# Products of zeros on TensorE at the end of self attention and at the start of cross attention

## The diff under test

`zero_products` issues products of the 128 by 128 float32 tile of zeros with itself. Six of them go behind self attention's last values, into a bank of scores whose exponentials are taken. Eight more go behind the four that clear the bank of sums `po` at the start of cross attention, and one behind each of the twenty-one pieces of `before`, all into `po`, which holds zeros until the first values.

```diff
+    def zero_products(bank, times):
+
+        for n in range(times):
+            nc.tensor.matmul(bank[:, 0:P], zeros[:], zeros[:], start=True, stop=True)
...
                             values(i - 1)
                         for item in thirds[i][2]:
                             side_item(item)
+                        if i == len(steps):
+                            zero_products(ps[:, 0], 6)
...
                             for n in range(C // P):
                                 nc.tensor.matmul(po[:, n * P:(n + 1) * P], zeros[:], zeros[:], start=True, stop=True)
 
+                            zero_products(po, 2 * C // P)
+
                             def side_item(item):
...
                             for item in before:
                                 side_item(item)
+                                if item[0] == "piece":
+                                    zero_products(po, 1)
```

## The computation

```python
x = _layernorm(x + attn(x))             # causal self attention, rotary positions
x = _layernorm(x + xattn(x, ctx_1024))  # the stages around the change
x = _layernorm(x + ffn(x))              # 8 experts, top 2

def _L0_xattn_ref(q, kv, Wq, Wkv, Wc):
    qp = jnp.einsum('bld,ed->ble', q, Wq)
    scores = jnp.einsum('bld,bmd->blm', qp, kv)
    idx = jnp.argmax(scores, axis=-1)
    mem = jnp.take_along_axis(kv, idx[..., None], axis=1)
    mkv = jnp.einsum('bld,ed->ble', mem, Wkv)
    mk, mv = jnp.split(mkv, 2, axis=-1)
    qh = qp.reshape(b, l, h, dh).transpose(0, 2, 1, 3)
    logits = jnp.einsum('bhld,bmd->bhlm', qh, mk) * scale
    attn = jax.nn.softmax(logits, axis=-1)
    out = jnp.einsum('bhlm,bmd->bhld', attn, mv)
```

## Where the time went without the edit

| | us |
|---|---|
| time, median of 3 launches | 1168.49 (1166.35 to 1168.73) |
| the profiled execution's own time | 1165.02 |
| its span | 1163.3 |
| TensorE matmul busy in the span | 1024.2 (88%) |
| VectorE busy | 867.1 (75%) |
| ScalarE busy | 590.6 (51%) |
| GpSimd busy | 285.5 (25%) |
| mean granted TensorE clock | 0.938 of full |
| granted clock, 685 to 704 us | 0.53 |

### Its profile

One profiled execution on the slowest core, in us unless ns is written; L12 is line 12 of the kernel. 1 busy time (PEld: TensorE's weight loads), 2 busy tenths in 40 slices (PEclk: granted clock), 3 DMA queues, 4 the chain that ended last, 5 costly groups with the idle time before them and its releaser, 6 DMA issues. The chain is left out here.

```text
span 1163.3 us, 17821 instructions
## 1 busy us (share of the span) xinstructions
PE 1024.2 (88%) x6184; PEld 505.4 (43%) x6184; DVE 867.1 (75%) x1770; ACT 590.6 (51%) x819; POOL 285.5 (25%) x268
## 2 busy tenths in 40 slices
PE   7858999999999999999889879989899868879990
PEld 3423333333333333216778632332323216768880
DVE  4977989988888888504789969979788824755554
ACT  1323565566666666684644315755556542423432
POOL 6742211101114230002310047402020111242222
PEclk9978999999999999999989959999989887999995
DMA  5885050053001000000101024302010001242216
GB/s 192 283 247 111 1 109 2 1 95 101 2 1 55 14 1 1 1 1 32 55 28 40 1 92 130 103 15 65 28 61 25 27 22 47 65 147 74 74 55 221
DMA packets 68889, 76.33 MB, mean 66 GB/s; under 512 B 8828, under 2 KB 62972, under 8 KB 68796
## 3 DMA queue, kind: packets, MB, share of 16 engines
q1 hardware_dynamic: 63276, 63.68, 19.7%
q0 software_dynamic: 3408, 9.34, 2.3%
q10 hardware_dynamic: 2112, 2.10, 0.6%
HBM read 45.37 MB, written 29.15 MB: 64 GB/s over the span
## 5 line engine op out<-in xcount | busy, mean ns | idle before, releaser
L607 DVE TENSOR_REDUCE piece_max<-self_banks 128x1 f32<-128x512 f32 (+3 forms) x640 | 349.0, 604 | 48.9 <-PE self_banks L472 30.9
L554 ACT ACTIVATE early<-self_banks 128x1024 f32<-128x1024 f32 (+3 forms) x320 | 273.6, 895 | 171.6 <-PE self_banks L490 169.8
L1695 DVE TENSOR_REDUCE cross_piece_max<-banks 128x1 f32<-128x512 f32 x256 | 164.0, 683 | 32.3 <-PE banks L1585 31.0
L1667 ACT ACTIVATE cross_probs<-banks 128x1024 f32<-128x1024 f32 x128 | 126.5, 1022 | 100.3 <-PE banks L1608 98.3
L500 PE MATMUL self_banks<-early,V 128*17 128x512 f32 (+3 forms) x1280 | 149.5, 539 | 1.8 <-ACT early L554 1.6
L429 POOL TENSOR_SCALAR_AFFINE_SELECT early<-early 128x512 f32<-128x512 f32 x64 | 40.6, 634 | 359.5 <-ACT early L554 359.2
L1585 PE MATMUL banks<-kx_few,stackx 97*128 97x512 bf16 x256 | 97.6, 421 | 17.3 <-DVE cross_piece_max L1695 8.7
L472 PE MATMUL self_banks<-late 96*128 96x512 bf16 (+3 forms) x256 | 82.4, 343 | 2.2 <-DVE piece_max L607 1.4
L1608 PE MATMUL banks<-stackx,kx_few 99*128 99x512 bf16 x256 | 80.4, 399 | 0.7 <-DMA stackx<-cross_shift 0.6
L1585 PEld LDWEIGHTS banks<-kx_few,stackx 97*128 97x128 bf16 x256 | 25.6, 101 | 109.9 <-DVE cross_piece_max L1695 57.7
L1617 PE MATMUL banks<-cross_probs,vx_few 128*17 128x512 f32 x512 | 71.8, 634 | 0.4 <-ACT cross_probs L1667 0.4
(11 more groups left out here) (325 smaller groups left out, 1842.5 us busy)
## 6 DMA issues: line engine op xcount, KB each, us to landing
stackx<-xparts SPq DMA_DIRECT2D x96, 64.0 KB, 2.3
xin<-sent SPq DMA_DIRECT2D x39, 129.0 KB, 2.0
late<-kparts SPq DMA_DIRECT2D x3, 1536.0 KB, 16.6
qparts<-late SPq DMA_DIRECT2D x8, 384.0 KB, 3.2
kparts<-late SPq DMA_DIRECT2D x8, 384.0 KB, 4.6
late<-qparts SPq DMA_DIRECT2D x2, 1536.0 KB, 9.8
xparts<-xparts_sb SPq DMA_DIRECT2D x8, 384.0 KB, 2.7
o_tok<-in_w SPq DMA_DIRECT2D x4, 768.0 KB, 5.4
```

The costliest lines, as they stand in the source:

```text
L554: nc.scalar.activation(probs[:, i % 3, 2 * pair:2 * pair + 2, st["off"]:C], ps[:, 2 * pair:2 * pair + 2, st["off"]:C], ACT.Exp, scale=SCAL ...
L607: nc.vector.tensor_reduce(piece_max[:, u % 2, pc["row"], pc["at"]:pc["at"] + 1], slot[:, 0:pc["w"]], AX.X, ALU.max).then_inc(side_read, 1)
L1667: nc.scalar.activation(probs[:, i % 3, 2 * pair:2 * pair + 2], ps[:, 2 * pair:2 * pair + 2], ACT.Exp, scale=SCALE).then_inc(probs_ready, 1)
L1695: nc.vector.tensor_reduce(piece_max[:, u % 2, pc["row"], pc["at"]:pc["at"] + 1], slot[:, 0:pc["w"]], AX.X, ALU.max).then_inc(side_read, 1)
```

## On the chip

New time over old: 0.9978, so close to no change.

| | before | after |
|---|---|---|
| time, median of 20 launches each | 1167.13 us | 1164.34 us |
| ratio after to before, 95% interval | | 0.9978 (0.9969 to 0.9987) |
| span of the profiled execution | 1163.3 us | 1162.6 us |
| mean granted TensorE clock | 0.938 | 0.950 |
| granted clock, 685 to 704 us | 0.53 | 1.00 |

By the ratio the change makes the kernel 2.6 us faster, 1.5 to 3.6 us by the interval; the forecast was 1167.2 us, 1164.8 to 1169.8. All 20 launches after have a mean granted clock of 0.946 to 0.951.

The account below looks back on a forecast made before the run. TensorE was to bound self attention's end and the search's start, VectorE cross attention's first 14 us. Net 0.9 us (clock held; otherwise 0.6 lost) and 0.7 were put together as 1.3 off 1168.49: 1167.2 us, range 1164.8 to 1169.8.

Parts of the forecast that it names:

- Self attention's end: the products delay the transposes by 0.6 us.: Behind self attention's last values: six products of zeros outlast the wait for ScalarE's copy, so the search starts 0.6 us later.
- The clock held there is worth 1.5 us.: Search stage's first 4 us, before at a granted clock of 0.62: at the full clock they take 1.5 us less.
- Whether the clock holds is a matter of two in three.: Search's start, behind 1.08 us of idle: clock holds with chance two in three, netting 0.9 us; otherwise it costs 0.6 us.
- Cross attention's head: the clock rises after three busy microseconds and the first piece comes 0.5 us late.: Cross attention's start: of twelve products seven run at half speed, five at full, ending 0.5 us after the first piece could start.
- Behind it VectorE paces, and a piece with its product fits below 0.60 us.: Cross attention's pieces: VectorE takes 0.60 us each; TensorE's piece with its product, 0.45 us at full clock, fits below that.
- The pause before the turn may lower the clock.: Cross attention, 1.53 us of idle before the turn: may lower the clock, which five products behind it would raise in time.
- From the first scores on VectorE starved for about 1.2 us, of which 1 comes back, 0.7 net.: Cross attention from 699.19 us, 3.5 us at half speed: VectorE starved about 1.2 us, about 1 returns; net gain 0.7 us.
- The strongest way to slower, a clock that zeros don't raise.: Both places: twelve products end 1.5 us later, pieces cost 5.6 us, search 0.6 us late: 1176 us; slower by over 0.2% 0.13.
- Together 1.3 us.: Whole kernel: self attention's end and cross attention together take 1.3 us, 0.1%, off the median of 1168.49 us.

## Afterwards

### Why the prediction missed: the gain in cross attention was sized from one lucky trace

The main cause of the gain: TensorE's clock is at 2.4 GHz when cross attention's steps begin, so that VectorE hardly waits for pieces there, 0.3 us in all where it waited 1.2, 3.5, 3.3 and 2.9 us in four traces without the products. From the stage's first product of zeros to the second transposition of the maxima it takes 26.49 and 26.79 us in the two traces with all the products in cross attention, and 26.93, 29.42, 29.23 and 28.83 us, 28.60 in the mean, in four without any: 2.0 us. A kernel with these products alone took 1165.20 us, a ratio of 0.9978 (0.9962 to 0.9994), as much as the whole change. By the traces the end of self attention adds less: from its last values to the search's first product of the context, 9.03 us against a mean of 9.80 in the five traces without products of zeros there (9.45, 9.35, 8.46, 10.74, 10.98), which is 0.8 us; the kernel with only this part had a ratio of 0.9988 (0.9973 to 1.0003). The sum, 2.8 us, fits the measured 2.6.

The launch times alone do not rank the two parts. With three products behind self attention and none in cross attention the ratio was 0.9972 (0.9960 to 0.9984), 3.3 us faster, although cross attention ran at the half clock; its trace shows 1.3 us at self attention's end, and the rest is not explained. So by the launches products at either place pay by themselves, and that cross attention's is the larger rests on the distances in a few traces. That the clock rises does not: its mean over the launch was 0.946 to 0.951 in all twenty launches after, 0.942 to 0.950 in the twelve with the products in cross attention alone, and 0.933 to 0.942 in 42 launches of the kernel before.

Point by point:

- *Self attention's end: the products delay the transposes by 0.6 us.* Right: they start 1.79 us behind the last values instead of 1.20. With three products instead of six there was no delay, and the clock held too.
- *The clock held there is worth 1.5 us.* The mechanism was right, the size was not: from the search's first transpose to the context's first product it was 6.54 us and became 5.55, so 1.0. Over the four traces in which the clock fell it was 7.2 us in the mean, 1.65 above the 5.55, so 1.5 holds as a mean and not for the trace that it was read from. At the full clock a part of the stretch waits for ScalarE's copies (0.24 us of idle between the transposes).
- *Whether the clock holds is a matter of two in three.* With products it held in three traces of three. The other side of the bet was left out: without products it fell in four traces of five, for 3.4 us in two and 6.8 us in two, and held in one; with so few traces the products may owe a part of that to luck. The 0.8 us found for this part is near the 0.9 forecast for a clock held, but by other terms: a mean over launches in which the clock falls or not.
- *Cross attention's head: the clock rises after three busy microseconds and the first piece comes 0.5 us late.* It rose 3.8 us behind the first of the twelve products of zeros (four that clear the bank and the eight added), and the first piece came 0.9 us late; in two more traces with these twelve it rose after 4.5 and 3.0 us, and the piece came 1.1 and 0.4 us late. The first scores came 0.6 us late in the mean of the two kernels with all of cross attention's products, where the forecast had 0.3.
- *Behind it VectorE paces, and a piece with its product fits below 0.60 us.* Right; the pieces came 0.60 us apart or closer. *The pause before the turn may lower the clock.* It didn't: 1.00 from 694 to 697 us.
- *From the first scores on VectorE starved for about 1.2 us, of which 1 comes back, 0.7 net.* This is the step that failed. In the trace read before, the half clock ended 3.5 us behind the first scores. In a second trace of the same kernel it lasted for ten, VectorE waited 3.5 us in all, and the second transposition of the maxima came 2.5 us later. The other two traces without products there look like the second (waits of 3.3 and 2.9 us). The mean wait was thus 2.7 us and not 1.2, and 2.4 of it came back; the term was worth 2.0 us net, three times the forecast. The mechanism was right, and its size was read from the one short trace of four.
- *The strongest way to slower, a clock that zeros don't raise.* It rose in each of the three traces that had the twelve in one go. The 0.85 us for a piece with its product at the half clock is real: with the products behind the pieces alone, four pieces ran so before the clock rose.
- *Together 1.3 us.* The terms do not add up to it. Two in three of 0.9 us less one in three of 0.6 is 0.4 us for self attention's end, and with 0.7 for cross attention 1.1 us; with the clock held for certain it is 1.6. The cost of a clock that falls was left out of the weighting.

The forecast gain of 1.3 us was therefore half of the 2.6 measured, and it was taken from a median of three launches, 1168.49 us, where twenty gave 1167.13; the two together put the time 0.5 us below the range.

Neither half of cross attention's products made the kernel faster by itself. With the eight at the head alone the clock rose and fell again among the pieces, which came one each 0.60 us with no product of zeros between: ratio 1.0010 (0.9993 to 1.0027). With those behind the pieces alone the ratio was 1.0011 (0.9992 to 1.0030), although its trace shows the stage 1.3 us shorter and its launches have a mean clock of 0.940 to 0.951; that contradiction is not resolved.

By the Trainium skill, page "TensorE: Matmul & The Clock Gate", section "What's actually happening", the number of matmuls that run at half speed at a kernel's start varies between executions of the same kernel. The traces show the same in the middle of one: the kernel before has 23.9 us of half clock around cross attention's start in one execution and 30.7 in the other. The same page, in "HAM oscillation — how this bites in real kernels", reckons the penalty as half of the time at half clock, which would be an estimate of 8.5 to 12 us here for the 17 to 24 us that the change removes. The measurement decides: about 2 us. Through the sixteen pieces, about half of that time, VectorE set the pace, one piece each 0.60 us at either clock.

### What to carry to other kernels

Price a change of the clock only over the stretch where TensorE paces, but take that stretch from several traces: with pauses of 1 to 2 us the clock's falls come and go between executions, and the one trace at hand may be a lucky one. Products of zeros must fill the pauses up to the stretch that is wanted fast: raised at the head and followed by one matmul each 0.60 us, the clock fell again before the steps began. And they must fit into waits: with three behind self attention instead of six the search's products of the context began 0.6 us sooner, and the clock was at full in the one trace taken.

### What the runs showed of the hardware

- The same pauses of TensorE (0.79 and 1.08 us, with 0.63 us of transposes between) lowered the granted clock in four traces and not in a fifth; one of 1.87 us did so in five of eight. These stretches at the half clock lasted 3.4 or 6.8 us.
- Products of zeros count as work for the clock: it rose 3.0, 3.8 and 4.5 us after the first of twelve in one go in three traces, while nothing else ran on TensorE.
- One piece each 0.60 us did not keep the full clock in the trace with the head alone: it fell about 5.7 us after the first piece. With a product of zeros beside each it held over the 9 us of the sixteen pieces and the 1.5 us pause behind them, in the two traces that had both.
